# TensorE issues the cosine products of head pairs 1 to 3 behind the score products of the same pair, in a two-layer graph-attention kernel

## The chip, the cores and the metric

The kernel runs on one core of one Trainium2 chip. The metric is the device time of one execution in microseconds. The kernel before was run three times; its median is 4283.85 us (4280.77 to 4287.65).

The engines are named as in the profile: PE is TensorE (matrix products), PEld its weight loads, DVE is VectorE, ACT is ScalarE, POOL is GpSimd, SP is the engine that issues most DMAs.

## The reference, cut to what matters

64 graphs of 256 nodes with 512 features go through two attention layers over the same adjacency matrix. Layer 0 is a masked attention with 4 heads. Layer 1 has 8 heads of 64 features and gates each attention weight with a cosine similarity:

```python
m = embs @ map_w.T + map_b
n = sem / norm                                  # m by heads, each row to length 1
cos = einsum('bhsd,bhtd->bhst', n, n)
cos_adj = (cos > THRESHOLD)
scores = einsum('bhsd,bhtd->bhst', q, k) / sqrt(dk)
p_attn = softmax(where(sm, NEG, scores)) * keep
adj = cos_adj * p_attn
out = relu((adj @ sem_h) @ gcn_W.T / (adj.sum(-1) + 1))
```

## The kernel before, in words

Each graph is held as two blocks of 128 nodes. Layer 0 works on single heads, layer 1 on four pairs of heads (pair 0 to 3), where one head lies in partitions 0 to 63 and the other in 64 to 127. Weights and activations are split into a high and a low part, and every projection and head product is three passes.

The work is software-pipelined over graphs: one round computes the layer-1 attention of graph a together with layer 0 and the projections of graph n = a + 1 (L225 `rounds`). There is one round without an attention (graph 0 alone), 63 rounds with both parts (62 in a loop, one behind it), and one last round with the attention alone.

What a round does stands in one list, `ORDER` (L50). Every engine walks the same list in order (`steps`, L234) and does of each step what falls to it: a name is a step of layer 0 or of a projection for graph n, a tuple such as ("score", 1) is an attention step of graph a for a head pair. So the list is at once the program order of PE, ACT, DVE and POOL. Engines wait for one another by counting semaphores. The part of the list that matters here:

```python
"exp2", ("factor", 0), "s3", "exp3", ("score", 1), "sum1", ("value", 0), ("exp_a", 1), ("exp_b", 1),
"sum2", ("cos", 1), "pt0", "pt1", "sum3", ("back", 0), "pt2", ("turn", 1), "pt3", ("score", 2), "av",
("value", 1), ("exp_a", 2), ("factor", 1), ("exp_b", 2), ("back", 1), "wo0", ("cos", 2), "wo1",
("factor", 2), ("turn", 2), "norm1", ("score", 3), ("value", 2), ("back", 2), "ht1a", "ht1b",
("exp_a", 3), ("exp_b", 3), ("cos", 3), "m0", ("turn", 3), "m1", "m2", "stats0", ("value", 3), "vv0",
```

What the steps of a pair p do:

- score: PE multiplies q and k of the pair into banks 0 and 1 (`head_products`, L737, 12 matmuls); DVE adds the mask and takes the row maxima (L581).
- exp_a, exp_b: ACT takes the exponentials, two tiles for each head (L450).
- cos: PE multiplies the normalised rows with themselves into banks 2 and 3 (also L737, 12 matmuls, `bank<-nrm` in the profile); before that it waits until DVE has read the cosine products of pair p - 1. DVE compares with the threshold and multiplies into the exponentials (L591).
- turn: PE transposes the gated weights (L710, `ident,att`) in two halves, the first when DVE is done with the first head, the second with the other; ACT copies them out (L456).
- value: PE multiplies them with the values into bank 4 (L745, `uT,v`); ACT copies the result out (L460, tile oT).
- back: PE transposes that (L790); DVE scales it (L607, tile rel); POOL adds it to the residual (L386).
- factor: DVE computes the denominators (L596 to L601).

Of layer 0: s2 issues the score products of heads 2 and 3 (L737, `bank<-qkm`); exp0 to exp3 are ACT's exponentials (L476); sum0 to sum3 normalise on DVE (L630) and POOL (L393); pt0 to pt3 are PE's transposes (L710, `ident,prob`), which ACT copies out (L483); av multiplies with the values (L745, `ptm,v`); wo0 and wo1 project back, one for each node block (L725, `w_o`), and DVE adds the residual (L636) and takes the row statistics (L508); norm1 is the layer norm, its root on POOL (L338), the rest on DVE (L521). ht1a and ht1b transpose the normalised rows (L710, `ident,h`); ACT (L464) and DVE (L613) write the high and the low part. m0 to m3 are the first projection of layer 1 (L717, `hT,w_map`); q, k and vv follow.

PE has no work of its own in exp, sum, factor, norm and stats. SP's DMAs (loading x and adj, moving the residual, storing) wait for semaphores of steps that the change does not move.

Of the kernel before, what the change touches and what calls it, by code (L numbers as in the profile page):

```python
# [23 lines left out]
def gnn_two_layers(nc, x, adj, wq, wk, wv, wo, bo, map_t, map_b, q_t, q_b, k_t, k_b, gcn_map, gcn_map_b, gcn_t, out):  # L24
# [31 lines left out]
             ("exp_a", 3), ("exp_b", 3), ("cos", 3), "m0", ("turn", 3), "m1", "m2", "stats0", ("value", 3), "vv0",  # L56
             ("factor", 3), "rstd0", "m3", "vv1", "q0", "norm0", "k0", "ss", "q1", ("back", 3), "q2", "k1", "rt",
             "q3", "k2", "bc0", "bc1", "k3"]
    PRODUCTS = [s for s in ORDER if isinstance(s, str) and s[:3] not in ("exp", "sum", "sta", "rst", "nor", "mas", "mid")]

    BORROWED = {"ht0a": 4, "ht0b": 5, "s0": 4, "s1": 5, "ss": 0, "rt": 1, "bc0": 2, "bc1": 3}
    LONG = [s for s in PRODUCTS if s not in BORROWED]
    assert len(LONG) % 2 == 0
    bank_of = BORROWED | {s: 6 + k % 2 for k, s in enumerate(LONG)}

    BY_VECTOR = [s for s in PRODUCTS if s[:2] != "pt"]

    HIGHS = [s for s in PRODUCTS if s[:2] in ("ht", "qk", "av") or (s[0] in "mqk" and s[1].isdigit())]

    def in_psum(n, name):

        return len(PRODUCTS) * n + PRODUCTS.index(name) + 1

# [14 lines left out]
    with ctx:  # L90
# [140 lines left out]
            body(G - 2, G - 1, False)  # L231
            body(G - 1, None, False)

        def steps(a, n, more):  # L234
            return [s for s in ORDER if (isinstance(s, tuple) and a is not None)
                    or (isinstance(s, str) and n is not None and (more or s not in ("stats0", "rstd0", "norm0")))]

        def flat(ap):
# [70 lines left out]
        def _(pool):  # L309
# [43 lines left out]

            def body(a, n, more):
                for s in steps(a, n, more):
                    kind, p = s if isinstance(s, tuple) else (s, None)
                    if kind == "mask0":
# [64 lines left out]
        def _(act):  # L422
# [12 lines left out]

            def body(a, n, more):
                for s in steps(a, n, more):
                    kind, p = s if isinstance(s, tuple) else (s, None)
                    if a is None and kind in SPLIT_AT:
# [58 lines left out]
        def _(dve):  # L498
# [40 lines left out]

            def body(a, n, more):  # L540
                for s in steps(a, n, more):
                    kind, p = s if isinstance(s, tuple) else (s, None)
                    if a is None and kind in SPLIT_AT:
# [133 lines left out]
        def _(pe):  # L677
# [69 lines left out]
                return last  # L747

            def body(a, n, more):
                for s in steps(a, n, more):  # L750
                    kind, p = s if isinstance(s, tuple) else (s, None)
                    if a is None and kind in FOLD_AT:
                        fold(FOLD_AT[kind])
                    if a is None and kind in ("qk0", "wo0", "m0", "q0", "k0", "vv0"):
# [3 lines left out]
                        else:  # L758
                            pe.wait_ge(stage_lo, {"qk0": 3, "wo0": 4, "m0": 6, "q0": 8, "k0": 10}[kind])
                    if kind in PRODUCTS:  # L760
                        full = bank[bank_of[kind]]
# [105 lines left out]
                    elif kind in ("bc0", "bc1"):  # L867
# [5 lines left out]
                        last.then_inc(product_full, 1)  # L873

            rounds(pe, body)


def build(nc, args):
    gnn_two_layers(nc, *args)
# [25 lines left out]
```

## Time and profile before

| | |
|---|---|
| median of 3 runs | 4283.85 us (4280.77 to 4287.65) |
| span of the profiled execution, first to last instruction | 4282.9 us |
| what the median has above that span | 0.95 us |
| PE busy, share of the span | 4022.1 us, 94% |
| DVE, ACT, POOL busy | 61%, 46%, 31% |
| instructions | 104934 |

The execution's own time stands in no table beside its span; the difference of 0.95 us to the median is what lies around the span, and run to run scatter. The profile's timeline lists instructions in order of time, merged where they follow on one another: start, duration, engine, line, operation, output and inputs, count, and in brackets how long the engine had stood idle before them and who released it. The ends of matmuls are modelled, so the distance from one start to the next is the safer reading of a step's length.

### The profile page before, as it was taken

What the parts mean: (1) busy time and instruction counts of PE and PEld (TensorE: products, weight loads), DVE (VectorE), ACT (ScalarE), POOL (GpSimd) and SP (SyncE); (2) the same over time, 40 slices, a digit from 0 to 9 for tenths busy, and PEclk for the clock granted to TensorE, in tenths of its full rate; (3) what the DMA queues carried; (4) which work ended last, traced back from release to release, by engine and by line L of the source; (5) the groups of instructions that cost most, each with busy time, mean ns of one, the idle gap of its engine ahead of it and who ended that gap; (6) DMA issues with size and microseconds to landing.
All of it is one profiled execution on the core that took longest, in us unless ns stands there. A gap on an engine that the chain in (4) does not pass through costs nothing.

```text
span 4282.9 us, 104934 instructions
## 1 busy us (share of the span) xinstructions
PE 4022.1 (94%) x32976; PEld 3437.6 (80%) x32976; DVE 2621.5 (61%) x9426; ACT 1977.1 (46%) x5583; POOL 1327.0 (31%) x2007
## 2 busy tenths in 40 slices
PE   8999999999999999999999999999999999999998
PEld 7788788787887887878878878788787787887876
DVE  4666666656666666566666666666666666566565
ACT  3444544544445444444454444444544444445444
POOL 2233232332333333323233333232333332323322
PEclk8999999999999999999999999999999999999999
DMA  2000000000000000000000000000000000000000
GB/s 83 16 31 26 20 31 20 26 31 15 31 26 20 31 18 28 31 15 31 26 20 31 15 31 29 17 31 26 20 31 15 31 26 20 31 26 20 31 15 27
DMA packets 65544, 111.77 MB, mean 26 GB/s; under 512 B 20880, under 2 KB 22448, under 8 KB 65520
## 3 DMA queue, kind: packets, MB, share of 16 engines
q1 hardware_dynamic: 64928, 110.12, 7.4%
q0 software_dynamic: 592, 1.35, 0.1%
q8 instruction: 13, 0.21, 0.0%
q14 instruction: 11, 0.09, 0.0%
HBM read 44.34 MB, written 33.55 MB: 18 GB/s over the span
## 4 chain that ended last, share of the span: by engine, by line
PE 72%; DVE 10%; issue 8%; ACT 7%; POOL 2%; DVEq 1%; ACTq 0%; DMA 0%; POOLq 0%
PE bank L717 36%; PE bank L725 15%; PE bank L710 6%; PE bank L745 6%; PE bank L737 4%; ACT prob L476 3%; PE bank L860 3%; ACT att L450 2%; DVE att L591 2%; DVE hT L613 2%; DVE x_mid L636 2%; DVE att L581 2%; POOL rstd L338 1%; PE bank L872 1%; PE bank L790 1%
## 5 line engine op out<-in xcount | busy, mean ns | idle before, releaser
L450 ACT ACTIVATE att<-att,nmax 128x256 f32<-128x256 f32 x1024 | 505.7, 499 | 0.1
L581 DVE CUSTOM_DVE_ANT_0 att<-bank,mask 128x256 f32<-128x256 f32 x1024 | 371.4, 418 | 186.8 <-PE bank L737 186.8
L393 POOL TENSOR_SCALAR prob<-prob,rsum 128x256 f32<-128x256 f32 x512 | 238.5, 481 | 649.8 <-DVE rsum L630 649.8
L456 ACT ACTIVATE uT<-bank 128x512 f32<-128x512 f32 x512 | 292.2, 598 | 315.0 <-PE bank L710 308.7
L591 DVE SCALAR_TENSOR_TENSOR att<-bank,att 128x256 f32<-128x256 f32 x1024 | 389.8, 420 | 70.8 <-ACT att L450 37.0
L717 PE MATMUL bank<-hT,w_map 128*128 128x256 f32 x3072 | 406.0, 285 | 21.5 <-DVE hT L613 21.3
L717 PE MATMUL bank<-qkm,w_q 128*128 128x256 f32 x3072 | 419.5, 286 | 0.0
L717 PE MATMUL bank<-hT,w_qkv 128*128 128x256 f32 x3072 | 399.7, 287 | 14.6 <-DVE hT L613 14.5
L717 PEld LDWEIGHTS bank<-hT,w_map 128*128 128x128 f32 x3072 | 381.9, 189 | 39.0 <-DVE hT L613 31.7
L717 PE MATMUL bank<-qkm,w_k 128*128 128x256 f32 x3072 | 411.6, 283 | 0.0
L717 PEld LDWEIGHTS bank<-hT,w_qkv 128*128 128x128 f32 x3072 | 373.5, 190 | 36.3 <-DVE hT L613 22.9
L717 PEld LDWEIGHTS bank<-qkm,w_q 128*128 128x128 f32 x3072 | 384.8, 189 | 7.2
L717 PEld LDWEIGHTS bank<-qkm,w_k 128*128 128x128 f32 x3072 | 381.3, 189 | 8.7
L725 PE MATMUL bank<-w_v,hT 128*128 128x512 f32 x1536 | 385.6, 400 | 0.0
L490 ACT ACTIVATE q<-bank,bias_q 128x256 fp32r<-128x256 f32 x256 | 121.3, 474 | 563.2 <-PE bank L717 563.2
L386 POOL TENSOR_TENSOR x_res<-x_res,rel 128x256 f32<-128x256 f32 x256 | 187.7, 733 | 537.3 <-DVE rel L607 537.3
L725 PEld LDWEIGHTS bank<-w_v,hT 128*128 128x128 f32 x1536 | 278.9, 188 | 82.3 <-issue 24.2
L710 PE MATMUL bank<-ident,att 128*128 128x128 f32 x2048 | 297.8, 278 | 29.6 <-DVE att L591 23.1
L400 POOL TENSOR_TENSOR ptm<-ptm 128x256 f32<-128x256 f32 x256 | 156.9, 613 | 538.8 <-DVE qkm L644 538.8
L490 ACT ACTIVATE qkm<-bank,bias_m 128x256 fp32r<-128x256 f32 x256 | 121.4, 474 | 392.1 <-PE bank L717 392.1
L378 POOL TENSOR_TENSOR nrm<-ptm,nrm 128x512 fp32r<-128x512 f32 x128 | 163.1, 1297 | 448.6 <-ACT nrm L493 448.6
L476 ACT ACTIVATE prob<-prob,nmax 128x256 f32<-128x256 f32 x512 | 253.7, 497 | 98.6 <-DVE nmax L623 98.6
(122 smaller groups left out, 7570.7 us busy)
## 6 DMA issues: line engine op xcount, KB each, us to landing
x_in<-x SPq DMA_DIRECT2D x64, 512.0 KB, 3.4
x_res<-x_mid SPq DMA_DIRECT2D x64, 512.0 KB, 3.1
out<-x_res SPq DMA_DIRECT2D x64, 512.0 KB, 2.8
adj<-adj SPq DMA_DIRECT2D x64, 64.0 KB, 2.5
att<-gcn_map POOLq DMA_DIRECT2D x2, 512.0 KB, 8.5
x_mid<-wq SPq DMA_DIRECT2D x1, 512.0 KB, 5.2
x_res<-wk SPq DMA_DIRECT2D x1, 512.0 KB, 6.5
v<-wv SPq DMA_DIRECT2D x1, 512.0 KB, 7.5
```

The costliest lines, as they stand in the source:

```text
L386: g.tensor_tensor(part, part, rel[:, :, :], ALU.add).then_inc(res_added, 1)
L393: last = g.tensor_scalar(prob0[:, hd, c, :], prob0[:, hd, c, :], rsum0[:, hd, c:c + 1], 0.0, ALU.mult, ALU.add)
L450: s_.activation(e_sl, e_sl, ACT.Exp, bias=nmax1[:, p, c, e:e + 1], scale=-1.0, accum_out=esum1[:, p, c, e:e + 1]).then_inc(exp1_done, 1)
L456: s_.activation(uT[:, e, :], t_bank[e][:, :], ACT.Copy).then_inc(uT_ready, 1)
L476: last = s_.activation(prob0[:, hd, c, :], prob0[:, hd, c, :], ACT.Exp, bias=nmax0[:, hd, c:c + 1], scale=-1.0, accum_out=esum0[:, hd, c:c ...
L490: s_.activation(dst[:, 0, t, :], bank[bank_of[kind]][:, 0:N], ACT.Identity, bias=bias[:, t:t + 1]).then_inc(high_done, 1)
L581: v_.tensor_tensor_reduce(out=att[:, p % 2, e, c, :], in0=score_bank[e][:, c * N:c * N + N], in1=mask1[:, c, :], scale=-SCALE, scalar=FLT_ ...
L591: v_.scalar_tensor_tensor(e_sl, gram_bank[e][:, c * N:c * N + N], COS_THRESHOLD, e_sl, ALU.is_gt, ALU.mult, accum_out=usum1[:, p, c, e:e + ...
L710: last = t_.transpose(dst[:, b * 128:b * 128 + 128], src_of(outer, c), ident[:, :])
L717: last = t_.matmul(dst, w(ws, k)[:, t * 128:t * 128 + 128], rhs[:, rs, k, :], start=(k == 0 and i == 0), stop=(k == KT - 1 and i == 2))
L725: last = t_.matmul(dst, lhs[:, ls, k, c * 128:c * 128 + 128], w(ws, k), start=(k == 0 and i == 0), stop=(k == chunks - 1 and i == 2))
L745: last = t_.matmul(dst[64 * e:64 * e + 64, :], v[:, jc, (hd0 + e) * DH:(hd0 + e + 1) * DH], rhs(e, jc), start=(jc == 0), stop=(jc == C - 1))
```

## The change

PE gets an order of its own. `MERGED` is `ORDER` without the cos steps of pairs 1 to 3, which are put directly behind the score steps of the same pairs. Only PE's body uses it; ACT, DVE and POOL walk `ORDER` as before. Pair 0 keeps its places. The waits of each step go with it.

```diff
+    MERGED = [x for s in ORDER if s not in (("cos", 1), ("cos", 2), ("cos", 3))
+              for x in ((s, ("cos", s[1])) if s in (("score", 1), ("score", 2), ("score", 3)) else (s,))]
...
-        def steps(a, n, more):
-            return [s for s in ORDER if (isinstance(s, tuple) and a is not None)
+        def steps(a, n, more, order=ORDER):
+            return [s for s in order if (isinstance(s, tuple) and a is not None)
...
             def body(a, n, more):
-                for s in steps(a, n, more):
+                for s in steps(a, n, more, MERGED):
```

PE's order around the three places, before and after:

```
before: score1 value0 cos1 pt0 pt1 back0 pt2 turn1 pt3 score2 av value1 back1 wo0 cos2 wo1 turn2
        score3 value2 back2 ht1a ht1b cos3 m0 turn3
after:  score1 cos1 value0 pt0 pt1 back0 pt2 turn1 pt3 score2 cos2 av value1 back1 wo0 wo1 turn2
        score3 cos3 value2 back2 ht1a ht1b m0 turn3
```

## Rows read from the trace of the kernel before

**Rows 1.** The page: PE's busy time, and the chain that ended last by engine
```profile
PE 4022.1 (94%) x32976; PEld 3437.6 (80%) x32976; DVE 2621.5 (61%) x9426; ACT 1977.1 (46%) x5583; POOL 1327.0 (31%) x2007
PE 72%; DVE 10%; issue 8%; ACT 7%; POOL 2%; DVEq 1%; ACTq 0%; DMA 0%; POOLq 0%
```

**Rows 2.** Windows: length, busy PE, PEld, DVE, ACT, POOL, granted clock, DMA, GB/s
```profile
2006.09:2072.08 65.99, 62.42 (x516) 53.39 (x515) 40.69 (x148) 30.67 (x87) 20.57 (x31) 1.00 0.07 25
2038.35:2044.15 5.80, 4.44 (x44) 3.13 (x43) 4.80 (x19) 2.64 (x8) 1.57 (x3) 1.00 0.00 0
...
4250.59:4282.90 32.31, 18.42 (x169) 12.27 (x168) 16.07 (x82) 15.79 (x47) 5.43 (x6) 0.96 0.09 33
```

**Rows 3.** Timeline of PE in a middle round: cos0, then s2
```profile
2017.96 0.98 PE L737 MATMUL bank<-nrm 64*128 64x256 f32 x12
2018.82 0.98 PE L737 MATMUL bank<-qkm 64*128 64x256 f32 x12
```

**Rows 4.** Timeline of PE, same round: score1, value0, cos1, later pt2
```profile
2021.35 0.98 PE L737 MATMUL bank<-k,q 64*128 64x256 f32 x12
2022.25 1.08 PE L745 MATMUL bank<-uT,v 128*64 128x256 f32 x8
2023.27 0.98 PE L737 MATMUL bank<-nrm 64*128 64x256 f32 x12
...
2026.87 0.63 PE L710 MATMUL bank<-ident,prob 128*128 128x128 f32 x4 [0.58 <-ACT ptm L483]
```

**Rows 5.** Timeline of ACT, same round: oT of pair 0, pt0 and pt1 copied
```profile
2023.91 0.36 ACT L460 ACTIVATE oT<-bank 128x256 f32<-128x256 f32 x1
...
2026.15 1.06 ACT L483 ACTIVATE ptm<-bank 128x512 f32<-128x512 f32 x2
```

**Rows 6.** Timeline of ACT, same round: oT of pair 2, then hT
```profile
2040.39 0.38 ACT L460 ACTIVATE oT<-bank 128x256 f32<-128x256 f32 x1 [1.33 <-PE bank L745]
2042.51 1.08 ACT L464 ACTIVATE hT<-bank 128x512 fp32r<-128x512 f32 x2 [1.74 <-PE bank L710]
```

**Rows 7.** Timeline of PE, same round: score2, av, then wo0, cos2, wo1
```profile
2028.73 0.98 PE L737 MATMUL bank<-k,q 64*128 64x256 f32 x12
2029.65 1.95 PE L745 MATMUL bank<-ptm,v 128*64 128x256 f32 x16
...
2033.14 1.65 PE L725 MATMUL bank<-w_o,oT 128*128 128x512 f32 x6
2034.72 0.98 PE L737 MATMUL bank<-nrm 64*128 64x256 f32 x12
2035.63 1.66 PE L725 MATMUL bank<-w_o,oT 128*128 128x512 f32 x6
```

**Rows 8.** Timeline of DVE, same round: wo0's sum, first cos2 gate, wo1's sum, hT
```profile
2034.93 0.69 DVE L636 TENSOR_TENSOR x_mid<-bank,x_mid 128x512 f32<-128x512 f32 x1 [1.02 <-PE bank L725]
...
2036.26 0.41 DVE L591 SCALAR_TENSOR_TENSOR att<-bank,att 128x256 f32<-128x256 f32 x1
...
2037.63 0.69 DVE L636 TENSOR_TENSOR x_mid<-bank,x_mid 128x512 f32<-128x512 f32 x1
...
2043.32 1.28 DVE L613 SCALAR_TENSOR_TENSOR hT<-bank,hT 128x512 fp32r<-128x512 f32 x2
```

**Rows 9.** Timeline of PE, same round: turn2, value2, back2, ht1a and ht1b, cos3, m0
```profile
2037.13 1.30 PE L710 MATMUL bank<-ident,att 128*128 128x128 f32 x8
...
2039.26 1.08 PE L745 MATMUL bank<-uT,v 128*64 128x256 f32 x8
2040.83 0.44 PE L790 MATMUL bank<-ident,oT 128*128 128x128 f32 x2 [0.48 <-ACT oT L460]
2041.82 1.09 PE L710 MATMUL bank<-ident,h 128*128 128x128 f32 x8 [0.56 <-DVE h L521]
2042.84 0.98 PE L737 MATMUL bank<-nrm 64*128 64x256 f32 x12
2044.15 1.66 PE L717 MATMUL bank<-hT,w_map 128*128 128x256 f32 x12 [0.32 <-DVE hT L613]
```

## The prediction

> **What bounds the kernel now.** I read the page first. TensorE is busy 94% of the span and carries 72% of the chain that ended last; DVE has 10% of that chain, ACT 7% [rows 1]. So PE's list is nearly the whole time, but not all: somewhere the chain leaves PE. The windows say how much. A middle round lasts 65.99 us and PE is busy 62.42 of it [rows 2], so 3.57 us a round are waits of PE. Rounds repeat to a hundredth of a microsecond, so one round can be reasoned through and multiplied by 63. I then read the timeline of PE through one round, looking only for the brackets. They lie all between turn0 and m0; from m0 through the projections PE only issues. In that stretch the question for each moved block is not whether PE has time for it, but whether what comes behind it on PE is what another engine is waiting for.
>
> **What the change takes and gives.** No instruction is added or removed; three blocks of 12 matmuls change place in PE's list in each round with an attention. No queue but PE's changes, SP's and POOL's DMAs included. A block costs PE 0.86 us when another product of the same shape follows it: cos0 starts at 2017.96 and s2 at 2018.82 [rows 3]. Followed by another shape it costs 0.90: score1 to value0 [rows 4]. No new wait arises: cos p waits for DVE to have gated pair p - 1, and the turn of pair p - 1 stands ahead of score p and already waits for the same, so at its new place the count is reached. Does anyone gain from the earlier cosine product? Its only reader is DVE, whose order is unchanged. At cos1 DVE needs ACT's exponentials of pair 1, at cos2 it comes from wo0's statistics, at cos3 from hT; in none of these three places does it wait for PE. So being early is worth nothing in itself, and what counts is what is made late.
>
> **cos1 ahead of value0.** Now score1 starts at 2021.35, value0 at 2022.25 [rows 4]. With cos1 between, value0 starts 0.86 + 0.90 = 1.76 behind score1, at 2023.11. Waiting for value0 is ACT's copy oT, and behind it in ACT's list stand the four exponentials of pair 1 and the copies of pt0 and pt1. ACT took oT at 2023.91, without idle time, and pt0's copy at 2026.15 [rows 5]: ACT is busy throughout, and pt2 on PE then waits 0.58 for this copy [rows 4]. When can ACT start oT? Where ACT does wait for a value step, it starts 1.13 after it: value2 at 2039.26 (below), oT at 2040.39 [rows 6]. So oT starts at 2023.11 + 1.13 = 2024.24 in place of 2023.91, **0.33 us later**, ACT stands idle for that time, and pt2 waits 0.91 in place of 0.58. pt0 starts as before, since cos1 and value0 only exchange places; turn1, pt3 and score2 follow pt2 and are late by 0.33. Bounds: 0.28, if ACT starts at value0's modelled end (2023.11 + 1.08), to 0.90, a whole block, if ACT had no slack at all. I take 0.33, for it is worked out from the same pair of steps.
>
> **cos2 ahead of av.** score2 starts at 2028.73 and av right behind at 2029.65; cos2 now fills the time between wo0 and wo1, 0.91 us [rows 7]. With the change av is 0.86 later. Who waits for av? ACT and DVE copy it out, wo0 needs that, and DVE stands idle for 1.02 us until wo0 is there. From here the chain is DVE's: wo0's sum at 2034.93, its statistics, the gate of cos2 at 2036.26, wo1's sum at 2037.63 [rows 8]. DVE takes wo1's sum straight after the gate; wo1's product was over at about 2037.29 (2035.63 + 1.66), so the 0.91 us that wo1 gains on PE by cos2 leaving its place reaches nobody. Everything behind moves with wo0: **0.86 us**. Bounds: 0.91, the spacing to another shape, above; 0 below, if a wait ahead of wo0 that I don't see absorbs it. I take 0.86, for av, back1 and wo0 follow one another on PE, and only ACT's short copies lie between.
>
> In PE's list turn2 then has to wait. Its first half goes at 2037.13 [rows 9], when DVE has gated pair 2; that is now 1.19 later, while PE has lost cos2 as filler and waits instead.
>
> **cos3 ahead of value2.** Here PE has slack. value2 at 2039.26 becomes 1.19 + 0.86 later, back2 too, at about 2042.88; ht1a now waits 0.56 for the layer norm on DVE and starts at 2041.82, which with the shift is 2043.01, and behind back2 (0.2 us) about 2043.07 [rows 9]. So ht1a is late by some 0.05 over the shift. m0 waits for DVE's hT, which DVE starts at 2043.32 behind the score masks and back2's scaling; ACT's half of it, the first of two copies from 2042.51 to 2043.59, was over at 2043.05 [rows 6, 8], so 0.05 is hidden. cos3 is gone from between ht1b and m0, where it was 0.98 us of cover [rows 9]; the wait of m0, 0.32, becomes about 1.2, but m0's own start is set by DVE and doesn't move further. I take **0**, with ends of 0 and 0.3 (turn3's second half or m0 a little later). A gain is excluded while DVE sets m0.
>
> **The sum.** A round grows by 0.33 + 0.86 = 1.19 us, from 65.99 to 67.18. From m0 to turn0 nothing changes. 63 rounds give 75.0 us. The last round has the attention alone and holds all three blocks; each can delay its value step by up to 0.86, so 0 to 2.6; I take 1.6, since ACT's copy waits for value there but DVE takes part of it back. In all 76.6 us on a span of 4282.9, hence 4359.5; the median stands 0.95 above that span, which gives **4360 us** by the measure of the runs, 1.8% more.
>
> **The rule that speaks against this.** PE changes its tile shape when it goes from 64-row products to 128-row ones. By the rows such a change costs some 0.04 to 0.05 us (0.90 or 0.91 against 0.86) [rows 3, 4, 7]. Around the three places the old order has nine changes of shape, the new one four. The Trainium skill, page TensorEngine Tiling (Array Packing), section Key Properties, says that changing the tiling mode drains TensorE; the trace agrees in sign, with that 0.05 us. By the rule alone, taken for the bound, the change would be a gain.
>
> **Rivals.**
> - Faster. PE's issue is the bound, the waits of other engines follow PE and not the reverse; then five changes of shape fewer give 5 x 0.05 = 0.25 us a round, 16 us in all: 4268. For it: PE at 94%. Against it: it decides only where PE doesn't wait, and from turn0 to m0 PE waits in nearly every step. 0.05.
> - No change: ACT and DVE have slack at oT and wo0 that the timeline doesn't show, and PE only waits in other places: 4284. Against it are DVE's 1.02 us idle ahead of wo0's sum and ACT's unbroken row. 0.04.
> - Only av's delay counts (0.86 x 63 = 54, and 1 to 2 at the end), because ACT catches up before pt2: 4339, 0.07. Only oT's counts (0.33 x 63 = 21), because wo0's delay is caught up by DVE: 4305, 0.04. The point that decides is whether DVE takes wo1's sum straight after the gate.
> - Worse: cos3's move adds its 0.3, because turn3 or m0 is later than I hold: 1.49 x 63 = 94: 4379, 0.06. A fall of PE's clock with the longer waits belongs here; but the clock stands at 1.00 where PE is busy 4.44 of 5.80 us, and still at 0.96 over the last round with 18.42 of 32.31 [rows 2].
>
> **How the numbers follow.** The forecast, both terms, has 0.74; its own range is 1.05 to 1.35 us a round, 4350 to 4370. The range for 8 in 10 takes in the case of av alone below and most of the worse one above: 4336 to 4378; left out are the first two rivals and oT alone (0.13) and the ends. Slower by over 0.2% (some 8.6 us, about what a measurement of this kernel can tell from no change): 0.74 + 0.07 + 0.04 + 0.06 = 0.91. Within: 0.04. Faster: 0.05.
>
> **What would show it.** In the new profile a middle round lasts 67.2 us with PE busy no longer than before. ACT stands idle some 0.3 us ahead of oT of pair 0, released by PE's value; pt2 waits 0.9 for ACT; av starts 1.8 us behind score2; turn2 waits for DVE's gate about 0.9; ht1a's wait is near 0 and m0's near 1.2. If av is late but DVE's sum of wo0 is not, or if ACT takes oT without idle time, the sum is wrong by that term. If the round is shorter than 66 us, the reading of the bound is wrong.

## The result, and the profile after

The changed kernel takes **4367.62 us** (median of 4 runs, 4355.45 to 4374.68) against 4284.47 of the kernel before, a fourth run included: 1.019 times as long, 95% interval 1.0173 to 1.0208. Slower was forecast, at 4360 with a range of 4336 to 4378. The size is nearly right, but two errors that cancel are behind it, and the profile shows both.

The page of the changed kernel, PE's busy time and the chain by engine, which answer to [rows 1]:

```profile
span 4365.8 us, 104934 instructions
PE 3994.6 (91%) x32976; PEld 3448.3 (79%) x32976; DVE 2622.7 (60%) x9426; ACT 1986.3 (45%) x5583; POOL 1330.9 (30%) x2007
PE 82%; DVE 6%; ACT 5%; issue 5%; DVEq 1%; DMA 0%; ACTq 0%; POOL 0%; SPq 0%; POOLq 0%
```

The span is 82.9 us longer and PE is busy for 27.5 us less, so PE stands idle for 110.4 us more. The chain that ended last goes over PE for 82% in place of 72, although PE idles more: its shares alone don't tell whose wait has grown, the timeline does. The line numbers are two higher than before (L717 is L719, L737 is L739).

PE's timeline of a middle round at full clock: score1, cos1, value0, pt1 and pt2; score2, cos2, av, wo0 with wo1; turn2, cos3, value2, back2, ht1, m0. It answers to [rows 4, 7, 9].

```profile
2069.47 0.98 PE L739 MATMUL bank<-k,q 64*128 64x256 f32 x12
2070.29 0.88 PE L739 MATMUL bank<-nrm 64*128 64x256 f32 x12
2071.10 1.08 PE L747 MATMUL bank<-uT,v 128*64 128x256 f32 x8
...
2073.55 0.65 PE L712 MATMUL bank<-ident,prob 128*128 128x128 f32 x4 [0.78 <-POOL prob L395]
...
2075.20 0.63 PE L712 MATMUL bank<-ident,prob 128*128 128x128 f32 x4 [0.78 <-ACT ptm L485]
...
2077.07 0.98 PE L739 MATMUL bank<-k,q 64*128 64x256 f32 x12
2077.88 0.87 PE L739 MATMUL bank<-nrm 64*128 64x256 f32 x12
2078.68 1.95 PE L747 MATMUL bank<-ptm,v 128*64 128x256 f32 x16
...
2082.17 3.04 PE L727 MATMUL bank<-w_o,oT 128*128 128x512 f32 x12
2086.10 1.34 PE L712 MATMUL bank<-ident,att 128*128 128x128 f32 x8 [0.89 <-DVE att L593]
...
2088.20 0.87 PE L739 MATMUL bank<-nrm 64*128 64x256 f32 x12
2089.00 1.08 PE L747 MATMUL bank<-uT,v 128*64 128x256 f32 x8
2090.57 0.44 PE L792 MATMUL bank<-ident,oT 128*128 128x128 f32 x2 [0.48 <-ACT oT L462]
2090.86 1.09 PE L712 MATMUL bank<-ident,h 128*128 128x128 f32 x8
2093.18 1.65 PE L719 MATMUL bank<-hT,w_map 128*128 128x256 f32 x12 [1.23 <-DVE hT L615]
```

In the kernel before pt1 had waited less for POOL:

```profile
2025.42 0.65 PE L710 MATMUL bank<-ident,prob 128*128 128x128 f32 x4 [0.59 <-POOL prob L393]
```

ACT of the same round: the end of exp3, oT of pair 0 and the copies of pt0 and pt1, as in [rows 5]:

```profile
2071.95 0.19 ACT L478 ACTIVATION_READ_ACCUMULATOR prob<-prob,nmax 128x1 f32 x1
2072.23 0.38 ACT L462 ACTIVATE oT<-bank 128x256 f32<-128x256 f32 x1
...
2074.48 1.05 ACT L485 ACTIVATE ptm<-bank 128x512 f32<-128x512 f32 x2
```

The end of exp3 in the kernel before:

```profile
2023.82 0.19 ACT L476 ACTIVATION_READ_ACCUMULATOR prob<-prob,nmax 128x1 f32 x1
```

DVE of the same round, wo0's sum, the first gate of cos2, wo1's sum and hT, as in [rows 8]:

```profile
2083.95 0.69 DVE L638 TENSOR_TENSOR x_mid<-bank,x_mid 128x512 f32<-128x512 f32 x1 [1.01 <-PE bank L727]
...
2085.29 0.41 DVE L593 SCALAR_TENSOR_TENSOR att<-bank,att 128x256 f32<-128x256 f32 x1
...
2086.65 0.69 DVE L638 TENSOR_TENSOR x_mid<-bank,x_mid 128x512 f32<-128x512 f32 x1
...
2092.35 1.28 DVE L615 SCALAR_TENSOR_TENSOR hT<-bank,hT 128x512 fp32r<-128x512 f32 x2
```

Each step's distance from score1 (2021.35 before, 2069.47 after) tells how late it has become:

| step | before, us | after, us | later by |
|---|---|---|---|
| ACT's oT of pair 0 | 2.56 | 2.76 | 0.20 |
| pt2 | 5.52 | 5.73 | 0.21 |
| score2 | 7.38 | 7.60 | 0.22 |
| av | 8.30 | 9.21 | 0.91 |
| wo0's sum on DVE | 13.58 | 14.48 | 0.90 |
| first gate of cos2 | 14.91 | 15.82 | 0.91 |
| wo1's sum on DVE | 16.28 | 17.18 | 0.90 |
| hT on DVE | 21.97 | 22.88 | 0.91 |
| m0 | 22.80 | 23.71 | 0.91 |

So the delay arises in two steps, 0.2 at value0 and 0.7 at av, and from av on nothing adds to it and nothing absorbs it. At value0 ACT is held up by PE, as forecast: oT starts 0.28 us behind the last start of exp3, where it had been 0.09 (2023.91 against 2023.82), and 1.13 us behind value0, the distance that the forecast had taken from pair 2. The timeline shows no bracket there, since it prints gaps only from 0.15 us on. DVE takes wo1's sum 2.70 us behind wo0's in both kernels, although wo1 now follows wo0 on PE without a gap.

A round at full clock thus lasts 66.90 us in place of 65.99, and 63 times 0.91 is 57 us, not 83. The rest is in single rounds. The start of the rnT,pick product in the first and the last round with it, in the changed kernel:

```profile
96.59 0.74 PE L874 MATMUL bank<-rnT,pick 40*128 40x256 f32 x4
...
4327.43 0.74 PE L874 MATMUL bank<-rnT,pick 40*128 40x256 f32 x4
```

and in the kernel before:

```profile
90.25 0.74 PE L872 MATMUL bank<-rnT,pick 40*128 40x256 f32 x4
...
4248.31 0.74 PE L872 MATMUL bank<-rnT,pick 40*128 40x256 f32 x4
```

The 63 distances between them add up to 4230.84 us against 4158.06, that is 72.8 more. 63 x 0.91 = 57.3 of it is the longer round; the other 15 lie in ten rounds of 68.4 to 68.5 us. The graph ahead of the first of these marks took 6.3 us more (its order is the same in both kernels; over the runs below this mark lies between 84.35 and 93.11, and at 88.43 when the changed kernel is run again, so this is scatter), and the round behind the last one 3.8 more. Together 82.9.

In eight of the ten rounds m0 takes 2.6 to 2.9 us in place of 1.65; in the other two pt2 and turn1 behind it are slow, turn1 with 1.9 in place of 1.04. PE's timeline at two such places:

```profile
405.28 2.75 PE L719 MATMUL bank<-hT,w_map 128*128 128x256 f32 x12 [1.23 <-DVE hT L615]
...
657.89 0.96 PE L712 MATMUL bank<-ident,prob 128*128 128x128 f32 x4 [0.78 <-ACT ptm L485]
658.64 1.92 PE L712 MATMUL bank<-ident,att 128*128 128x128 f32 x8
```

Windows over these steps, over an undisturbed m0, and over the stretch from back2 to m0, first in a round whose m0 is undisturbed, then ahead of the slow m0 at 405.28 (length, busy PE, PEld, DVE, ACT, POOL, granted clock, DMA, GB/s):

```profile
405.28:408.03 2.75, 2.75 (x13) 2.75 (x14) 1.87 (x9) 1.41 (x6) 0.06 (x1) 0.53 0.00 0
...
2093.18:2094.67 1.49, 1.49 (x13) 1.49 (x14) 1.49 (x8) 1.41 (x6) 0.06 (x1) 1.00 0.00 0
658.64:660.56 1.92, 1.92 (x10) 1.92 (x10) 0.00 (x0) 1.20 (x2) 1.00 (x2) 0.50 0.00 0
...
2090.57:2093.18 2.61, 1.38 (x11) 1.09 (x11) 2.61 (x12) 1.63 (x5) 0.67 (x1) 1.00 0.00 0
402.67:405.28 2.61, 1.38 (x10) 1.09 (x11) 2.61 (x12) 1.63 (x5) 0.66 (x1) 1.00 0.00 0
```

The granted clock is 0.53 and 0.50 over the two slow steps: it has fallen to its lower level, 1.2 GHz. Eight of the ten falls begin at m0, behind its wait of 1.23 us; two begin at pt2, behind its wait of 0.76 to 0.78 and that of pt1. In the middle rounds of the kernel before there is none.

### The profile page after: what moved, and what is told of

It is laid out like the page before. It is cut to its first block, busy times and chain, and to the rows that moved or that the text cites. A ratio compares the mean times of both kernels' runs of the same rounds, so it can differ in the third digit from the quotient of the medians.

```text
span 4365.8 us, 104934 instructions
## 1 busy us (share of the span) xinstructions
PE 3994.6 (91%) x32976; PEld 3448.3 (79%) x32976; DVE 2622.7 (60%) x9426; ACT 1986.3 (45%) x5583; POOL 1330.9 (30%) x2007
## 4 chain that ended last, share of the span: by engine, by line
PE 82%; DVE 6%; ACT 5%; issue 5%; DVEq 1%; DMA 0%; ACTq 0%; POOL 0%; SPq 0%; POOLq 0%
PE bank L719 35%; PE bank L727 15%; PE bank L739 10%; PE bank L747 9%; PE bank L712 8%; PE bank L862 2%; ACT att L452 2%; DVE hT L615 2%; PE bank L792 2%; DVE att L593 2%; ACT oT L462 1%; DVE x_mid L638 1%; PE bank L874 1%; DVE att L583 1%; ACT ptm L485 1%
## 5 line engine op out<-in xcount | busy, mean ns | idle before, releaser
L719 PE MATMUL bank<-hT,w_map 128*128 128x256 f32 x3072 | 415.2, 289 | 78.7 <-DVE hT L615 78.6
L719 PEld LDWEIGHTS bank<-hT,w_map 128*128 128x128 f32 x3072 | 390.3, 193 | 98.3 <-DVE hT L615 91.0
L593 DVE SCALAR_TENSOR_TENSOR att<-bank,att 128x256 f32<-128x256 f32 x1024 | 390.1, 421 | 82.9 <-ACT att L452 50.2
L719 PE MATMUL bank<-hT,w_qkv 128*128 128x256 f32 x3072 | 399.9, 286 | 22.4 <-DVE hT L615 16.3
L719 PE MATMUL bank<-qkm,w_q 128*128 128x256 f32 x3072 | 420.2, 286 | 0.0
L719 PE MATMUL bank<-qkm,w_k 128*128 128x256 f32 x3072 | 411.2, 283 | 0.0
L719 PEld LDWEIGHTS bank<-hT,w_qkv 128*128 128x128 f32 x3072 | 373.7, 190 | 44.4 <-DVE hT L615 23.0
L719 PEld LDWEIGHTS bank<-qkm,w_q 128*128 128x128 f32 x3072 | 385.4, 189 | 7.0
L719 PEld LDWEIGHTS bank<-qkm,w_k 128*128 128x128 f32 x3072 | 381.2, 188 | 8.7
L712 PE MATMUL bank<-ident,att 128*128 128x128 f32 x2048 | 307.0, 284 | 86.6 <-DVE att L593 80.0
L712 PEld LDWEIGHTS bank<-ident,att 128*128 128x128 f32 x2048 | 228.2, 143 | 158.4 <-DVE att L593 108.3
```

The costliest lines, as they stand in the source:

```text
L593: v_.scalar_tensor_tensor(e_sl, gram_bank[e][:, c * N:c * N + N], COS_THRESHOLD, e_sl, ALU.is_gt, ALU.mult, accum_out=usum1[:, p, c, e:e + ...
L712: last = t_.transpose(dst[:, b * 128:b * 128 + 128], src_of(outer, c), ident[:, :])
L719: last = t_.matmul(dst, w(ws, k)[:, t * 128:t * 128 + 128], rhs[:, rs, k, :], start=(k == 0 and i == 0), stop=(k == KT - 1 and i == 2))
```

## The experiments

All times stand beside runs of the kernel before on the same chip (medians 4283.62 to 4285.36). "Round" is the usual distance between two rnT,pick products in PE's timeline, "falls" the rounds with an attention, but for the last, in which the profiled execution's clock fell to half. In the expectations, the delay theory says that a round grows by the delays of the table above, and the clock theory that the falls come from PE's longer waits.

| kernel | median, us | ratio (95%) | round, us | falls |
|---|---|---|---|---|
| cos1 alone | 4311.16 | 1.0064 (1.0047 to 1.0081) | 66.20 | 5, all at pt2 |
| cos2 alone | 4328.47 | 1.0100 (1.0083 to 1.0117) | 66.70 | 0 |
| cos3 alone | 4289.50 | 1.0012 (1.0002 to 1.0021) | 65.99 | 0 |
| changed, matmuls ahead of m0 | 4351.96 | 1.0155 (1.0138 to 1.0172) | 66.89 | 3, all at pt2 |
| changed, matmuls in three waits | 4348.52 | 1.0143 (1.0126 to 1.0160) | 66.91 | 0 |
| cos1 and cos2 | 4347.25 | 1.0144 (1.0127 to 1.0161) | 66.90 | 1, at pt2 |
| changed, again | 4377.47 | 1.0216 (1.0199 to 1.0233) | 66.91 | 24: 19 at m0, 5 at pt2 |
| cos2 in a wait of PE | 4307.10 | 1.0048 (1.0031 to 1.0065) | 66.35 | 0 |
| early norm | 4297.27 | 1.0030 (1.0020 to 1.0040) | 66.19 | 0 |
| early gate | 4250.03 | 0.9919 (0.9905 to 0.9932) | 65.42 | 0 |
| early gate, cos3 in a wait | 4254.66 | 0.9931 (0.9918 to 0.9945) | 65.52 | 0 |

**One block at a time.** Three kernels, each with one of the three moves:

```diff
-    MERGED = [x for s in ORDER if s not in (("cos", 1), ("cos", 2), ("cos", 3))
-              for x in ((s, ("cos", s[1])) if s in (("score", 1), ("score", 2), ("score", 3)) else (s,))]
+    MERGED = [x for s in ORDER if s != ("cos", 1)
+              for x in ((s, ("cos", 1)) if s == ("score", 1) else (s,))]
```

(and the same with 2 and with 3).

> Only cos1 is put behind its score; cos2 and cos3 keep their places. Delay theory with the sizes of the changed kernel's trace: ACT's copy oT of pair 0 is 0.20 us late, a middle round lasts 65.99 + 0.20 = 66.19 us, in all 63 x 0.20 + about 0.7 = 13 us more, 4297. With the sizes of the forecast: 0.33 a round, 66.32, 4306. Clock theory (granted clock falls only behind the long wait ahead of m0): m0's wait stays at 0.3 us, so no fall of the clock in the middle rounds. Rival (the matrix engine's issue is the bound, and the joined blocks save it time): 65.8 or less, 4275.

> Only cos2 is put behind its score. Delay theory with the sizes of the changed kernel's trace: av and wo0 are 0.69 us late, DVE takes wo1's sum still straight behind the gate of cos2, a round lasts 66.68 us, 63 x 0.69 + about 0.4 = 44 us more, 4328. With the sizes of the forecast: 0.86 a round, 66.85, 4339. Rival (wo1's earlier product shortens DVE's chain): 66.0 or less, 4284. Clock theory: m0's wait stays at 0.3 us (cos3 is still ahead of m0), no falls of the clock in middle rounds.

> Only cos3 is put behind its score. Delay theory: m0 is set by DVE, a round stays at 65.99 to 66.03 us where the clock is full. Clock theory: m0's wait grows from 0.3 to about 1.2 us as in the changed kernel, and in some of the 63 rounds the clock falls to half behind it, at 1.5 us each: with 5 to 15 such rounds 8 to 22 us more, 4292 to 4306. Rival (the falls need the other two moves as well, since they lengthen the waits of pt2 and turn2): no falls, 4284 to 4287.

The rounds are 66.20, 66.70 and 65.99: 0.21, 0.71 and nothing more than before, together 0.92, within a hundredth the 0.91 of the whole change. The sizes read from the changed kernel's trace hold, those of the forecast are too large. With cos2 alone the time is what both theories had (4328) and the clock doesn't fall. With cos1 alone the median is 14 us above the expected 4297, and the clock theory missed in part: m0's wait is short here, and yet the clock falls in five rounds, each time at pt2. PE's timeline at one of them:

```profile
1100.47 0.95 PE L712 MATMUL bank<-ident,prob 128*128 128x128 f32 x4 [0.78 <-ACT ptm L485]
1101.22 1.91 PE L712 MATMUL bank<-ident,att 128*128 128x128 f32 x8
```

So a fall can come behind a wait at pt2 of 0.78 in place of 0.58, with one as long at pt1 ahead of it. With cos3 alone m0 waits 1.24 us in every round:

```profile
2038.15 1.09 PE L712 MATMUL bank<-ident,h 128*128 128x128 f32 x8
2040.47 1.67 PE L719 MATMUL bank<-hT,w_map 128*128 128x256 f32 x12 [1.24 <-DVE hT L615]
```

The profiled execution has no fall at all and took 4282.44 us; the other nine runs took 4285.73 to 4293.07 at a mean granted clock of 0.994 to 0.995 against 0.996. A long wait at m0 can thus pass without a fall through a whole execution. The median of 4289.50 lies between what the clock theory (4292 to 4306) and its rival, that the falls need the other two moves as well (4284 to 4287), had foretold; for the nine other runs only the time and the mean clock are known, so it stays open how often the clock falls in them.

**Matmuls in the waits.** To the changed kernel matmuls are added that nobody needs, inside the waits of PE, into banks that nobody reads then:

```diff
                     elif kind in ("m0", "m1", "m2", "m3"):
+                        if kind == "m0" and a is not None:
+                            for _ in range(4):
+                                t_.matmul(t_bank[0][:, :], oT0[:, 0, 0, 0:128], w_o[:, 0, 0, :], start=True, stop=True)
```

> The changed kernel with four extra matmuls of 512 columns ahead of m0 in every round with an attention, into a bank that nobody reads at the time; their result is used by nobody. They are about 1 us of work inside m0's wait of 1.24. Clock theory: the falls of the clock in middle rounds go, every round lasts 66.90 us or up to 0.05 more, in all 4284 + 63 x 0.91 + 1 to 4 for the last round = 4343 to 4347, so the kernel with 252 more matmuls is some 15 to 25 us faster than the changed kernel. Rival (the falls have nothing to do with this wait, or come by chance): as many falls as in the changed kernel, 4360 to 4375, or later if the extra work delays m0.

Second, three more of them each ahead of pt1 and of pt2:

```diff
                         hd = int(kind[2])
+                        if a is not None and hd in (1, 2):
+                            for _ in range(3):
+                                t_.matmul(t_bank[2 - hd][:, :], oT0[:, 0, 0, 0:128], w_o[:, 0, 0, :], start=True, stop=True)
                         pe.wait_ge(prob0_done, H0 * n + hd + 1)
```

> The changed kernel with extra matmuls of 512 columns inside its three longest waits: four ahead of m0 as before, three ahead of pt1 and three ahead of pt2 (about 0.7 us each, inside waits of 0.8), all into banks that nobody reads at the time. Theory that the clock falls come from these waits, at m0 and at pt2: no falls at all in the 63 middle rounds, every round at 66.90 us or up to 0.1 more, 4341 to 4350, below the kernel with the filler ahead of m0 alone (4352) by some 5 us. Rival (falls of chance): 2 or more falls as before, 4350 to 4355, or more if the fillers make pt1 and pt2 late.

With the wait of m0 filled, no fall is left at m0, and three at pt2; with all three waits filled, none. PE's timeline ahead of m0, in the first of the two kernels:

```profile
2001.87 1.09 PE L712 MATMUL bank<-ident,h 128*128 128x128 f32 x8
2002.72 1.17 PE L844 MATMUL bank<-w_o,oT 128*128 128x512 f32 x4
2004.19 1.66 PE L719 MATMUL bank<-hT,w_map 128*128 128x256 f32 x12 [0.30 <-DVE hT L615]
```

252 matmuls more make the kernel 16 us faster than the changed one as first measured (4351.96 against 4367.62), while the round stays at 66.9 us. The 378 more on top of them give another 3.4 us, which the intervals don't tell from nothing; it is the profile that shows the falls at pt2 gone. All eight times of these two kernels (4344.50 to 4353.24) lie below all eight of the changed kernel (4355.45 to 4385.28), so the rival of falls by chance is out for m0. The first kernel's median lies 5 us above what was expected; the three falls at pt2, which had been left out of account, are about as much.

**cos3 put back, and the changed kernel once more.**

> cos1 and cos2 are put behind their scores, cos3 stays ahead of m0. Delay theory: rounds of 66.90 us as with all three, since cos3's move doesn't lengthen a round by itself. Clock theory: with m0's wait back at 0.3 us the clock doesn't fall at m0; at pt2 it may fall in a few rounds, as it did with cos1 moved alone: 4343 to 4352, some 15 to 25 us below the changed kernel on the same chip. Rival (cos3's move is free, the clock falls as often without it): the same time as the changed kernel, within 5 us.

> The changed kernel once more, beside the run before on the same chip: 4355 to 4375, rounds of 66.90 us at full clock and several of 68.4 with a fall at m0 or pt2.

With cos1 and cos2 moved and cos3 in its old place the round is the same 66.90, and the kernel takes 4347.25; the changed kernel on the same chip takes 4377.47, with 24 falls. So the third move, which by the order of the work is free, costs some 30 us here, and 23 falls more at 1.5 to 1.6 us each cover that. The changed kernel lies 10 us above its first measurement and 2 above what was expected: how often the clock falls differs from execution to execution (its eight runs show mean clocks from 0.985 to 0.993), and with it the time.

**How late is wo0?** cos2 in PE's wait between value1 and back1:

```diff
+    MERGED = [x for s in ORDER if s != ("cos", 2)
+              for x in ((s, ("cos", 2)) if s == ("value", 1) else (s,))]
```

> The kernel before, but PE issues cos2 between value1 and back1, where it waits 0.48 us for ACT's copy; cos1 and cos3 keep their places. Theory that what counts is only by how much wo0 is late: back1 and wo0 move by 0.90 - 0.48 = about 0.4 us, a round lasts 66.4, 63 x 0.4 = 25 us more, 4309. Rival (any place ahead of av or wo0 costs the whole block, 0.7 to 0.9): 66.7 to 66.9, 4328 to 4340. Rival (cos2 leaving its place between wo0 and wo1 is a gain): 66.0 or less.

The round is 66.35, 0.36 more, and the median 4307.10, as the first theory of this run has it. The same block costs 0.71 ahead of av, 0.36 in a wait ahead of wo0 and nothing behind wo0.

**An order that uses this.** The gate of cos2 on DVE (1.4 us) stands between the two sums that lead to the norm. First attempt, with the gate behind them (lines of the list cut to the steps that move):

```diff
-"wo0", ("cos", 2), "wo1",
-("factor", 2), ("turn", 2), "norm1", ("score", 3), ("value", 2), ("back", 2), "ht1a", "ht1b",
-("exp_a", 3), ("exp_b", 3), ("cos", 3), "m0",
+"wo0", "wo1", ("cos", 2),
+("turn", 2), "norm1", ("factor", 2), ("score", 3), "ht1a", "ht1b", ("value", 2),
+("exp_a", 3), ("exp_b", 3), ("back", 2), ("cos", 3), "m0",
+    FIRST = [x for s in ORDER if s != ("score", 3)
+             for x in ((s, ("score", 3)) if s == ("cos", 2) else (s,))]
```

(PE goes by `FIRST`.)

> A new order near the bound: on all engines cos2 stands behind wo1, so DVE takes wo1's sum and the statistics ahead of the gate of pair 2; factor2 behind norm1; ht1a and ht1b ahead of value2 and back2; and on PE alone score3 directly behind cos2, as a joined block, ahead of turn2. Theory (the chain from wo0 over DVE's statistics and norm to m0 sets the round, and the gate of cos2 stands in it): m0 comes 0.4 to 0.8 us earlier, a round of 65.2 to 65.6, 4235 to 4260. Rival (turn2, now behind a later gate, or PE's own work ahead of m0, takes it back): 66.0 or more, 4284 or later.

It missed: 66.19 us, the rival's case. The norm does come earlier (DVE's last part of it starts 4.47 us behind wo0's sum, in place of 5.76), but turn2 now waits for the later gate, and PE, which has value2, back2 and cos3 still ahead of m0, reaches m0 without a wait:

```profile
2040.73 1.34 PE L712 MATMUL bank<-ident,att 128*128 128x128 f32 x8 [1.03 <-DVE att L593]
2042.41 1.09 PE L712 MATMUL bank<-ident,h 128*128 128x128 f32 x8 [0.34 <-DVE h L523]
```

Second attempt, the gate ahead of both sums, in the microsecond in which DVE waits for wo0; score3 and factor2 move as well (lines cut as above):

```diff
-("exp_b", 2), ("back", 1), "wo0", ("cos", 2), "wo1",
-("factor", 2), ("turn", 2), "norm1", ("score", 3), ("value", 2), ("back", 2), "ht1a", "ht1b",
+("exp_b", 2), ("cos", 2), ("back", 1), "wo0", "wo1",
+("score", 3), ("turn", 2), "norm1", ("factor", 2), ("value", 2), ("back", 2), "ht1a", "ht1b",
```

> A new order on all engines: cos2 between value1 and back1, so that PE fills its wait for ACT and DVE gates pair 2 as the exponentials come, in the time in which it waits for wo0; wo1 directly behind wo0; score3 ahead of turn2; factor2 behind norm1; cos3 stays ahead of m0. Theory (the chain of DVE from wo0 to hT sets m0, and the gate of cos2 leaves it): wo0 is 0.4 us late and wo0's sum up to 0.3 more, the gate's 1.4 us and the wait of turn2 go, m0 comes 0.5 to 1.1 us earlier than in the kernel before, a round of 64.9 to 65.5, 4215 to 4255. Rival (as in the run with the early norm, another wait takes its place: back2 or ht1a behind a later value2): 66.0 or more, 4284 or later.

> The same order, and PE alone issues cos3 between value2 and back2, where it waits for ACT's copy, in place of ahead of m0. If back2 ends ahead of the norm, ht1a is not late and cos3 is free there: the same round as with cos3 ahead of m0, within 0.1 us, or up to 0.4 us less if m0 waits for PE. Rival: ht1a comes later by up to 0.4 us, and m0's bare wait lets the clock fall in some rounds: 5 to 35 us more than with cos3 ahead of m0.

The first of the two beats both kernels: 4250.03 us, 0.9919 (0.9905 to 0.9932) of the kernel before. DVE in a round of it, the first gate of cos2, wo0's sum, wo1's sum:

```profile
2013.65 0.42 DVE L591 SCALAR_TENSOR_TENSOR att<-bank,att 128x256 f32<-128x256 f32 x1
...
2015.73 0.68 DVE L636 TENSOR_TENSOR x_mid<-bank,x_mid 128x512 f32<-128x512 f32 x1
...
2017.05 0.67 DVE L636 TENSOR_TENSOR x_mid<-bank,x_mid 128x512 f32<-128x512 f32 x1
```

wo1's sum follows wo0's by 1.32 us in place of 2.70, and wo0's sum no longer waits for PE. In the second of the two, cos3 stands in the wait between value2 and back2: 65.52 a round, 0.1 more than with cos3 ahead of m0, so by the round the place ahead of m0 is the better one; the medians' intervals overlap. With cos3 in the wait, m0 waits as below in every round, and yet no fall shows, so the second half of this run's rival is not borne out:

```profile
2027.36 1.66 PE L719 MATMUL bank<-hT,w_map 128*128 128x256 f32 x12 [1.07 <-DVE hT L615]
```

The edit moves the gate, score3 and factor2 at once; what each is worth was not tried apart.

## Why the prediction was right, and where not

**The direction, and what sets the round: right.** That nobody waits for the earlier cosine products, that ACT's row of copies and exponentials and DVE's chain from wo0 to m0 pass a delay on undiminished, and that wo1's earlier product reaches nobody, is what the table of delays and the three single moves show. Of the waits foretold, turn2's 0.89 (about 0.9), ht1a's none and m0's 1.23 (near 1.2) came as stated; pt2's came to 0.78, not 0.9, because oT is less late. The rivals that had less or no delay are out: none of the kernels that only move these products in PE's list has a shorter round than before, and both terms count. One reading was not exact: the waits do not lie all between turn0 and m0, since PE waits 0.16 us for hT ahead of w_qkv in both kernels; the sum doesn't rest on it.

**The two terms of the sum: mis-sized.** "0.33 us later" for oT measured 0.20 to 0.21, and 0.86 for av measured 0.69 to 0.71, so 1.19 a round is 0.91. The step that failed is the price of a block, 0.86 + 0.90 for score and cos, taken from cos0 and s2 [rows 3] and score1 and value0 [rows 4]. Joined, score1 takes 0.82 and cos1 0.81 to the next start, 1.63 in place of 1.76; score2 and cos2 take 0.81 and 0.80. The 0.13 us less at value0 is just what oT is less late than forecast. The Trainium skill, page TensorEngine Tiling (Array Packing), section Key Properties, says that changing the tiling mode drains TensorE. The joined pair agrees in sign and is cheaper by more than the 0.05 us that the forecast read from the rows, but far from enough to turn the sign of the whole. Yet cos1 changes shape towards value0 just as score1 did, and takes 0.81 where score1 took 0.90; so a price for each change of shape does not explain the pair by itself. PE therefore reaches pt0 earlier, and pt1 waits 0.78 for POOL in place of 0.59, which the prediction did not have.

**cos3 at 0, and the clock: the step that failed.** By the order of the work cos3's move is free (65.99 us alone), as forecast. But it lays m0's wait bare, and the prediction, which named a fall of the clock beside its worse rival but gave it no time, let it go because it "stands at 1.00 where PE is busy 4.44 of 5.80 us" [rows 2]. That row was taken with cos3 still in front of m0, where PE waits 0.32 [rows 9]; it says nothing of a wait four times as long. Ten falls in the profiled execution are 15 of its 83 us; in the repeated one there are 24.

**The last round** took 3.8 us more in place of 1.6; half-clock stretches lie in it too, so its order alone is not measured.

**Sum.** 75 us were forecast for 63 rounds; the delay gives 57, the falls 15 in the first profile, the scatter of the first graph 6 and the last round 4. That 4360 lies close to 4367.62 is luck: the blocks were priced too high, and the falls and the scatter left out.

Open is what decides in which rounds the clock falls. Within an execution it isn't chance: in both profiles of the changed kernel two or three rounds in a row have a fall at m0, the third round after them has one at pt2, the second after that one at m0 again, and so on, as long as the series lasts (in the first profile no middle round has a fall behind 1426 us, in the second none between 1217 and 2152 us and none behind 3648). But runs of one and the same kernel differ in how long such series last. The wait's length alone doesn't decide either: cos3 alone, at 1.24 us ahead of m0, and the early gate with cos3 in a wait, at 1.07, had no fall between the first and the last round of their profiles. Both have shorter rounds (65.99 and 65.52) and shorter waits at pt1 and pt2; which of the two matters was not tried.

## What to carry to other kernels

Moving a product forward gains only if its reader waits for it; look first at what stands behind the new place and who waits for that, and price a move by the delay of that next step. Filler work ahead of a wait is worth keeping even where the wait's end is set by another engine: taking it away can cost nothing in one round and a fall of TensorE's clock in the next. Here it cost some 30 us with cos1 and cos2 moved, and about 4 without. Where a chain on another engine sets the round, change that engine's order: an order with the same gate moved into DVE's idle time, and score3 and factor2 with it, made the kernel 0.8% faster.

## What the runs showed of the hardware

- In some rounds TensorE's clock falls behind waits of 0.76 to 1.24 us, where the waits of the kernel before (up to 0.6) let it stand at 1.00. What comes ahead of a fall is transposes with waits between them: from back2 to m0 PE is busy 1.38 of 2.61 us, the same in a round with a fall as in one without. Not every such wait does it: behind turn2's 0.89, and its 1.03 with the early norm, no fall begins in any middle round. The granted clock then is 0.50 for a few microseconds, and the round gets 1.5 to 1.6 us longer. With matmuls put into the waits the profiled rounds have no fall behind them. The Trainium skill, page TensorE: Matmul & The Clock Gate, section A second HAM failure mode: psum-queue depth-cycling, describes another kernel, in which TensorE idles briefly and often between groups of matmuls and its clock swings between the two levels. The trace agrees, with waits no longer than 1.24 us. No run here separates the waits from the transposes around them.
- Two head products in a row with the same tile shape, score1 and cos1, cost 0.82 + 0.81 us, apart 0.90 each. In the changed kernel the weight load of cos1 starts at 2070.17, 0.12 us ahead of its first matmul at 2070.29, while that of score1 starts with its first matmul. PEld's timeline there:

```profile
2069.47 0.77 PEld L739 LDWEIGHTS bank<-k,q 64*128 64x128 f32 x12 [0.17 <-DVE nmax L625]
2070.17 0.79 PEld L739 LDWEIGHTS bank<-nrm 64*128 64x128 f32 x12
```

  Between cos0 and s2, also of the same shape, the gain is smaller (0.86), and in the kernel before the weight load of s2 starts with its first matmul, both at 2018.82; why, was not tried.
